# A decoder layer on eight cores: x loaded by tokens, queries by tile for the first sequence, one-scalar norms, other orders

### What does this kernel compute?

```python
def attn(x):                                   # self attention without weights
    s = einsum('bid,bjd->bij', x, x)
    return einsum('bij,bjd->bid', softmax(s, axis=1), x)      # softmax over the rows
def xattn(q, k, v, mask):                      # 77 keys of ctx, 16 heads of width 16
    Q, K, V = heads(q @ w_q.T), heads(k @ w_k.T), heads(v @ w_v.T)
    s = where(mask, -1e9, Q @ K.T / 4)
    return merge(softmax(s) @ V) @ w_o.T + b_o
def ffn(x):                                    # all 256 tokens are also routed to the heavy part
    ff = lambda x, g, w1, b1, w2, b2: gelu(rms_norm(x, g) @ w1 + b1) @ w2 + b2
    return ff(x, *light) + ff(x, *heavy)       # hidden widths 128 and 1024
x = layernorm(x + attn(x))
x = layernorm(x + xattn(x, ctx, ctx, mask))
x = layernorm(x + ffn(x))
```

### What does the change do?

`xs` is no longer made by transposes (`turn_x`) and copies (`copy_x`): it is a further input, loaded in two DMAs of 256 KB each on ScalarE's queue, behind the second half of the first xT, which moves there from SyncE's queue. The warm-up has 7 products. The first sequence's x1T and queries are made for each tile (three parts in all, two of 128 tokens and one of 256, in banks 4, 7 and 4), and the units of stage B go tile by tile, both head groups of a tile in turn. The norms of stages A and B are `scalar_tensor_tensor` with one scalar and a broadcast operand in place of `tensor_scalar` with two scalars. All five streams have another order of calls; cut here to stage A and the beginning of B.

```diff
-WARM_UP = 10
+WARM_UP = 7
...
 CTX_BANKS = (7, 6, 7, 6)
-X_BANKS = (4, 5)
 KV_BANK = 5
-TURN_BANK = 4
+TURN_BANKS = (4, 7, 4)
+QUERIES = TOK * GROUPS + GROUPS
 T_BANK = 5
 PV_BANK = 7
...
-    block, j = divmod(u, TOK)
-    b, gr = divmod(block, GROUPS)
+    t, gr = divmod(u, GROUPS)
+    b, j = divmod(t, TOK)
...
+        def turn_part(i):
+
+            return (0, slice(i * P, (i + 1) * P), P) if i < TOK else (1, slice(0, SEQ), SEQ)
+
+        def turned(i):
+            return psum[:, TURN_BANKS[i], 0:DT * turn_part(i)[2]].rearrange("p (a c) -> p a c", a=DT)
+
+        def query_part(i):
+
+            part, gr = divmod(i, GROUPS)
+            return part, gr, turn_part(part)
+
+        def query_out(i):
+            part, _, (_, _, n) = query_part(i)
+            return psum[:, TURN_BANKS[part], 0:n]
 
 
         xt_loaded = [sem(f"xt_loaded{d}") for d in range(DT)]
         xt_last_loaded = sem("xt_last_loaded")
-        x_turned, x_copied = sem("x_turned"), sem("x_copied")
+        x_loaded = [sem(f"x_loaded{b}") for b in range(SEQS)]
...
-            for d in range(DT):
-                sp.dma_start(xT[:, 0, d], x_t[:, 0, d]).then_inc(xt_loaded[d], 16)
+            sp.dma_start(xT[:, 0, 0], x_t[:, 0, 0]).then_inc(xt_loaded[0], 16)
...
 
+            act.dma_start(xT[:, 0, 1], x_t[:, 0, 1]).then_inc(xt_loaded[1], 16)
+            act.dma_start(xs[:, 0], x_tok[:, 0]).then_inc(x_loaded[0], 16)
+            act.dma_start(xs[:, 1], x_tok[:, 1]).then_inc(x_loaded[1], 16)
...
-            def copy_x(b):
-                act.wait_ge(x_turned, b + 1)
-                s_.activation(xs[:, b].rearrange("p j d -> p (j d)"), psum[:, X_BANKS[b], :], ACT.Copy).then_inc(x_copied, 1)
-
             def a_scale(t):
                 b, j = divmod(t, TOK)
-                act.wait_ge(x_copied, b + 1)
+                act.wait_ge(x_loaded[b], 16)
...
-            def copy_x1t(b):
-                act.wait_ge(x1_turned, TOK * (b + 1))
-                s_.activation(x1T[:, b], turned, ACT.Copy).then_inc(x1t_copied, 1)
-
-            def copy_q(k):
-                b, gr = divmod(k, GROUPS)
-                act.wait_ge(q_done, k + 1)
-                s_.activation(qT[:, b, gr], query_out, ACT.Copy).then_inc(q_copied, 1)
+            def copy_x1t(i):
+                b, cols, _ = turn_part(i)
+                act.wait_ge(x1_turned, i + 1 if i < TOK else TILES)
+                s_.activation(x1T[:, b, :, cols], turned(i), ACT.Copy).then_inc(x1t_copied, 1)
+
+            def copy_q(i):
+                _, gr, (b, cols, _) = query_part(i)
+                act.wait_ge(q_done, i + 1)
+                s_.activation(qT[:, b, gr, cols], query_out(i), ACT.Copy).then_inc(q_copied, 1)
...
             a_exponentials(0)
-            copy_x(0)
             a_exponentials(1)
             a_scale(0)
             a_scale(1)
             a_exponentials(2)
-            copy_x(1)
             a_exponentials(3)
             a_scale(2)
             a_scale(3)
             copy_k()
             copy_x1t(0)
+            copy_q(0)
+            copy_x1t(1)
+            copy_q(1)
             copy_v(0)
-            copy_q(0)
-            copy_q(1)
+            copy_q(2)
+            copy_x1t(2)
+            exponentials(0)
+            copy_q(3)
+            copy_v(1)
+            exponentials(1)
+            copy_q(4)
             high_w1(0, 0)
-            copy_v(1)
             high_w1(1, 0)
-            copy_x1t(1)
-            exponentials(0)
-            exponentials(1)
-            copy_q(2)
...
             def a_norm(t):
                 dve.wait_ge(a_rstd, t + 1)
-                v.tensor_scalar(x1[:, t], resid[:, t], mean_var[:, A, t, 0:1], rstd[:, A, t:t + 1],
-                                ALU.subtract, ALU.mult).then_inc(x1_ready, 1)
+                v.scalar_tensor_tensor(x1[:, t], resid[:, t], mean_var[:, A, t, 0:1], rstd[:, A, t:t + 1].to_broadcast([P, D]),
+                                       ALU.subtract, ALU.mult).then_inc(x1_ready, 1)
...
             a_residual(0)
+            a_inverse(3)
             a_statistics(0)
-            a_inverse(3)
             a_moment(0)
             a_residual(1)
+            a_norm(0)
             a_statistics(1)
+            a_residual(2)
             a_moment(1)
-            a_norm(0)
+            a_statistics(2)
+            a_moment(2)
             a_norm(1)
-            a_residual(2)
             a_residual(3)
-            a_statistics(2)
+            a_norm(2)
             a_statistics(3)
-            a_moment(2)
             a_moment(3)
-            a_norm(2)
+            mask_scores(0)
             a_norm(3)
-            mask_scores(0)
             row_maxima(0)
             mask_scores(1)
             row_maxima(1)
             mask_scores(2)
+            sum_rows(0)
             row_maxima(2)
             mask_scores(3)
-            sum_rows(0)
+            sum_rows(1)
             row_maxima(3)
-            sum_rows(1)
             mask_scores(4)
-            inverse_rows(0)
...
-            def turn_x(b):
-                if b == 0:
-                    pe.wait_ge(ident_ready, 2)
-                    for d in range(DT):
-                        pe.wait_ge(xt_loaded[d], 16)
-                else:
-                    pe.wait_ge(xt_last_loaded, 16)
-                for j in range(TOK):
-                    for d in range(DT):
-                        e = t_.transpose(psum[:, X_BANKS[b], j * D + d * P:j * D + (d + 1) * P],
-                                         xT[:, b, d, j * P:(j + 1) * P], ident[:, :])
-                e.then_inc(x_turned, 1)
-
...
             def turn_x1(t):
                 b, j = divmod(t, TOK)
+                i = min(t, TOK)
                 pe.wait_ge(x1_ready, t + 1)
                 if t == 0:
                     pe.wait_ge(ident_ready, 2)
-                    pe.wait_ge(x_copied, 1)
-                if b > 0:
-                    pe.wait_ge(q_copied, GROUPS * b)
+                elif t < TOK:
+                    pe.wait_ge(a_added, TOK + t)
+                else:
+                    pe.wait_ge(q_copied, GROUPS)
+                at = 0 if t < TOK else j * P
                 for d in range(DT):
-                    e = t_.transpose(turned[:, d, j * P:(j + 1) * P], x1[:, t, d * P:(d + 1) * P], ident[:, :])
+                    e = t_.transpose(turned(i)[:, d, at:at + P], x1[:, t, d * P:(d + 1) * P], ident[:, :])
                 e.then_inc(x1_turned, 1)
 
-            def query(k):
-                b, gr = divmod(k, GROUPS)
-                if k == 0:
+            def query(i):
+                part, gr, (b, cols, _) = query_part(i)
+                if i == 0:
                     pe.wait_ge(wq_loaded, 16)
-                pe.wait_ge(x1t_copied, b + 1)
+                pe.wait_ge(x1t_copied, part + 1)
                 if gr > 0:
-                    pe.wait_ge(q_copied, k)
+                    pe.wait_ge(q_copied, i)
                 for d in range(DT):
-                    e = t_.matmul(query_out, wT[:, 0, d, gr * P:(gr + 1) * P], x1T[:, b, d],
+                    e = t_.matmul(query_out(i), wT[:, 0, d, gr * P:(gr + 1) * P], x1T[:, b, d, cols],
...
             def score(u):
                 b, gr, j = unit(u)
-                pe.wait_ge(q_copied, GROUPS * b + gr + 1)
+                pe.wait_ge(q_copied, u + 1 if b == 0 else TOK * GROUPS + gr + 1)
...
             a_score(0)
-            turn_x(0)
             a_score(1)
             a_score(2)
-            turn_x(1)
             a_score(3)
             a_context(0)
             a_context(1)
             project_k()
             a_context(2)
+            turn_x1(0)
             a_context(3)
-            turn_x1(0)
+            query(0)
+            project_v(0)
+            score(0)
             turn_x1(1)
-            project_v(0)
-            query(0)
-            score(0)
             query(1)
+            query(2)
             score(1)
-            project_v(1)
-            score(2)
             turn_x1(2)
             turn_x1(3)
+            query(3)
+            score(2)
+            project_v(1)
+            query(4)
             score(3)
-            query(2)
             turn_probs(0)
+            query(5)
             score(4)
             turn_probs(1)
-            query(3)
```

More of the change, by code:

```diff
@@ L54 @@
 CTX_BANKS = (7, 6, 7, 6)
-X_BANKS = (4, 5)
 KV_BANK = 5
-TURN_BANK = 4
+TURN_BANKS = (4, 7, 4)
+QUERIES = TOK * GROUPS + GROUPS
 T_BANK = 5
 PV_BANK = 7
+OUT_BANKS = (4, 4, 4, 4)
 XN_BANKS = ((2, 3), (5, 4))
-UP_BANKS = (0, 1, 2, 6)
+UP_BANKS = [(0, 1, 2, 6)[n % 4] for n in range(SEQS * FC)]
 DOWN_BANKS = (3, 3, 7, 5)
@@ L73, in unit, with decoder_layer @@
 def unit(u):
-    block, j = divmod(u, TOK)
-    b, gr = divmod(block, GROUPS)
+    t, gr = divmod(u, GROUPS)
+    b, j = divmod(t, TOK)
     return b, gr, j
-def decoder_layer(nc, x_t, ctx_t, w_att, rows, consts, mask, w1, w2, out):
+def decoder_layer(nc, x_t, x_tok, ctx_t, w_att, rows, consts, mask, w1, w2, out):
     with ExitStack() as stack:
```

(132 more changed lines are left out.)

114 lines of the change are left out of this document (56 added, 58 removed).

### What does the profiler show before the change?

The page is one execution under the profiler, slowest core; times in us unless marked ns, Lnnn a source line. Parts: engine busy times, 40 slices in busy tenths (PEclk is TensorE's granted clock), DMA queues, the critical chain, the costliest instruction groups (busy, mean ns, idle before and its releaser), DMA issues.

```text
span 75.0 us, 1462 instructions; the slowest of 8 cores (73.9 to 75.0 us)
## 1 busy us (share of the span) xinstructions
PE 67.2 (90%) x482; PEld 54.1 (72%) x482; DVE 50.9 (68%) x126; ACT 46.5 (62%) x112; POOL 41.5 (55%) x63
## 2 busy tenths in 40 slices
PE   5999999997979899898897999999999999999600
PEld 2368889774648566356653899999899999999500
DVE  0002349787999999979999826796990797742850
ACT  6101895252469999958899999966544736682000
POOL 5000003829388899994989994686996025310230
PEclk9999999999999999999999999999999999999999
DMA  0949999998400000000000000000000000300012
GB/s 1 254 116 247 227 272 228 264 338 315 196 25 7 7 0 0 0 0 9 0 0 13 0 0 0 0 0 0 0 9 0 0 0 4 122 23 0 0 50 90
DMA packets 2923, 5.28 MB, mean 70 GB/s; under 512 B 996, under 2 KB 1764, under 8 KB 2660
## 3 DMA queue, kind: packets, MB, share of 16 engines
q1 hardware_dynamic: 2916, 5.19, 24.9%
HBM read 4.64 MB, written 0.52 MB: 69 GB/s over the span
## 4 chain that ended last, share of the span: by engine, by line
PE 63%; DVE 21%; ACT 6%; issue 4%; POOLq 1%; POOL 1%; ACTq 0%
PE psum L1028 17%; PE psum L1037 16%; DVE probs L622 7%; PE psum L1068 6%; DVE row_max L629 6%; PE psum L857 6%; PE psum L881 5%; DVE row_sum L634 4%; PE psum L992 2%; ACT pT L433 2%; PE psum L969 2%; ACT expd L427 2%; PE psum L966 2%; PE psum L891 1%; PE psum L926 1%
## 5 line engine op out<-in xcount | busy, mean ns | idle before, releaser
L473 ACT ACTIVATE psum<-psum,consts_c 128x256 f32<-128x256 f32 x18 | 8.1, 448 | 6.2 <-PE psum L1028 6.2
L294 POOL TENSOR_TENSOR probs<-probs,row_max 128x616 f32<-128x616 f32 x8 | 9.7, 1216 | 3.4 <-DVE row_max L629 3.3
L1037 PE MATMUL psum<-w_h,hid_h 128*128 128x256 f32 x36 | 10.8, 299 | 0.0
L695 DVE TENSOR_TENSOR hid_l<-psum,hid_h 128x256 fp32r<-128x256 f32 x18 | 7.4, 419 | 4.9 <-ACT hid_h L479 4.8
L1028 PE MATMUL psum<-xn_h,w_h 128*128 128x256 f32 x36 | 10.2, 284 | 0.0
L1037 PE MATMUL psum<-w_l,hid_h 128*128 128x256 f32 x36 | 10.2, 282 | 0.0
L1028 PE MATMUL psum<-xn_l,w_h 128*128 128x256 f32 x36 | 10.2, 282 | 0.0
L1028 PE MATMUL psum<-xn_h,w_l 128*128 128x256 f32 x36 | 10.1, 280 | 0.0
L1037 PE MATMUL psum<-w_h,hid_l 128*128 128x256 f32 x36 | 10.1, 280 | 0.0
L283 POOL TENSOR_TENSOR rstd<-mean_var,neg_half 128x1 f32<-128x1 f32 x4 | 2.2, 552 | 12.1 <-DVE mean_var L607 12.0
L307 POOL TENSOR_TENSOR rstd<-mean_var,neg_half 128x1 f32<-128x1 f32 x4 | 2.3, 565 | 10.1 <-DVE mean_var L711 10.1
(11 more groups left out here) (93 smaller groups left out, 172.3 us busy)
## 6 DMA issues: line engine op xcount, KB each, us to landing
w_f<-w SPq DMA_DIRECT2D x2, 1152.0 KB, 14.7
wT<-w_att SPq DMA_DIRECT2D x4, 256.0 KB, 6.5
out<-resid SPq DMA_DIRECT2D x4, 128.0 KB, 1.7
rows_b<-rows SPq DMA_DIRECT2D x1, 384.0 KB, 10.8
xT<-x_t SPq DMA_DIRECT2D x2, 128.0 KB, 2.4
xT<-x_t SPq DMA_DIRECT2D x1, 256.0 KB, 3.9
ctxT<-ctx_t SPq DMA_DIRECT2D x1, 256.0 KB, 4.6
v_turn_rest<-v_f SPq DMA_DIRECT2D x4, 6.5 KB
```

Source lines behind the costliest of these rows:

```text
L294: g.tensor_tensor(part, part, row_max[:, u].unsqueeze(2).to_broadcast([P, GH, KEYS]), ALU.subtract).then_inc(shifted, 1)
L473: s_.activation(up_out(n), up_out(n), ACT.Gelu, bias=consts_c[:, c:c + 1]).then_inc(gelu_done, 1)
L695: v.tensor_tensor(hid_l[:, n % RING], up_out(n), hid_h[:, n % RING].bitcast(F32), ALU.subtract).then_inc(hid_low, 1)
L1037: e = t_.matmul(down_out(TOK * b + j), h[:, s, j * P:(j + 1) * P], w[:, c], start=(f == 0 and (b > 0 or j == 0) and h is hid_h and w is w2_h),
```

### What were the times without the change?

| | |
|---|---|
| time, median of 3 | 76.73 us |
| the profiled execution's own time | 76.79 us |
| its span (slowest core, core 1) | 75.0 us |
| spans of the 8 cores | 73.9 to 75.0 us |
| granted TensorE clock, mean per core | 0.986 to 0.999 |
| busy: TensorE, VectorE, ScalarE, GpSimd | 67.2, 50.9, 46.5, 41.5 us |
| chain that ended last: TensorE, VectorE, ScalarE | 63%, 21%, 6% |
| bytes moved by DMA | 5.28 MB, 4.64 MB of it read |
| DMA engines busy | from about 2 to about 21 us, then only with small transfers until the end |

### What was predicted before the run?

Chain mostly VectorE from 17.84 to 42.21 us, its work count unchanged, then TensorE full until the last product. Gains 1.1 + 0.9 + 1.2 + 0.1 - 0.5 = 2.8 us, so 73.9 us, between 72.0 and 75.8.

### What happened to the run time?

The kernel now needs 2.2% more time.

The changed kernel takes 78.31 us (median) against 76.75 us for the kernel before in the same rounds: ratio 1.0225, 95% interval 1.0198 to 1.0251. It is slower, with the whole interval above 1; the prediction had said 73.9 us. In some executions of every kernel here several or all cores run at a granted clock near 0.81 behind their start and the kernel takes 83 to 85 us (one of the six of the changed kernel, 84.03 us), so a time is set only beside times at the same clock, and otherwise cores and stretches with a granted clock of 1.00 are compared.

The account below looks back on a forecast made before the run.

Parts of the forecast that it names:

- Start: Before the first scores: seven warm-up products instead of ten save 1.1 us, the two x transposes left out 0.9 us.
- a load of this size took 2.4 us from issue, so it should be there by then: At the warm-up's end, near 3.9 us: the half of x on the second queue has landed; worth 1.3 us at most.
- Queries by tile: Wait for queries before the first scores, 2.3 us: half-size copy and query products, less work ahead, save 1.2 us.
- One-scalar norms: Norms on VectorE: 0.65 us each becomes perhaps 0.5, giving some 0.1 us on the path.
- Handed back in the middle: 17.84 to 42.21 us: smaller query copies, shared banks and weight splits with less time cost about 0.5 us.
- The rival: Extra 512 KB delays loads, key projection and weight casts; ScalarE, VectorE stall 4 us mid-stage: 77.9 us; slower chance 0.10.

### Why was the prediction wrong?

The time went from 76.75 to 78.31 us, by 1.56 us, and the slowest core's span by 1.4 us. The main cause is the added 512 KB of loads: the start, which was to bring 2.0 us, became 0.85 us later on the slowest core (first context product at 10.94 us instead of 10.09). With everything as changed but these loads, and the transposes back, it came at 9.4 us at the latest, still at a granted clock of 1.00. The rest of the change, which was to bring 0.8 us net, cost 0.6 us.

**Start: 1.1 us from the shorter warm-up and 0.9 us from the transposes left out.** The gain exists where the loads allow it. On core 1 the first context product comes at 8.15 us instead of 10.09, 1.94 us earlier: the scores start 1.28 us earlier, and 0.66 us less pass from the first score to the first context product. That this meets the forecast sum is partly luck, as core 1 was the slowest core before; the best core of each profile gained 0.5 us (8.68 to 8.15). The step that failed is "a load of this size took 2.4 us from issue, so it should be there by then". That was the median of two halves that one queue issued 0.45 us apart. Issued together on two queues, and without the added loads, the halves took 2.3 to 3.4 us and the later one landed no earlier than before. Now 512 KB of x by tokens go out behind them as well, and on the slowest core the halves took 3.9 and 4.1 us and landed at 4.67 and 4.86 us, where the warm-up had ended at 3.90. What is late differs from core to core: the first half of xT, the second sequence's xT (2.6 us of waiting on core 6), the key weights (2.2 us on core 4). The kernel before had no wait for a load on TensorE or ScalarE of any core, so its loads had slack that no row of the chain shows; the change spent it. As the time is that of the slowest of eight cores, the first context product went from 10.1 to 10.9 us in it.

The Trainium skill says in "DMA: Bandwidth & Descriptors", section "Queues, rings and completion order", that SyncE and ScalarE each own one ring on each of the same 16 DMA engines, and that an engine takes turns between rows with work. This case agrees: the eight cores moved 170 GB/s each in the mean of the first 8 us with two queues and 167 with one, and the loads of the first queue became slower (the second sequence's xT took 6.6 us instead of 3.9).

Three runs tie the loss to the bytes. The front alone (loads, no transposes, seven warm-up products), put into the kernel before, took 78.23 us at full clock (the kernel before 76.75, on another chip), with the mask load as one more late arrival; the whole change doesn't wait for the mask, so that it takes as long is chance. The changed kernel with x by transposes again stood nowhere more than 0.1 us for a load, and its latest key projection began at 11.4 us instead of 12.7; at the lower clock it took 83.14 us, where the kernel before took 83.26 us on that chip. With the loads and ten warm-up products the latest key projection was still at 12.7 us, and the kernel took 84.3 us there.

A second effect made it worse on two cores. After seven products TensorE stood 0.8 us (core 0) and 0.6 us (core 5) for xT, and then the sixteen score products took 6.39 and 5.67 us instead of about 4.0. Shortest, median and longest product of core 0 in ns, in the changed kernel and with ten warm-up products:

```profile
L875 PE MATMUL psum<-xT x16: 379/634/796, 4.7 to 10.7; 128*128 128x256 f32 x16
L875 PE MATMUL psum<-xT x16: 379/379/483, 4.7 to 8.6; 128*128 128x256 f32 x16
```

Products of 634 ns start 0.43 us apart, those of 379 ns 0.22 us: half the pace. The warm-up's products, 512 columns in 0.43 us, run at 1.2 columns a nanosecond, which is the lower of TensorE's two clock levels (1.2 and 2.4 GHz). The column of the granted clock reads 1.00 all the same, because the trace has no clock record ahead of the first change (at 10.15 us on core 0). In one profile a core fell back later: in the changed kernel with the units by head group again, core 7 stood 1.86 us for xT, and its products took 634 ns again, now with a granted clock of 0.50 in the row (window, length, busy us and count of TensorE, its weight loads, VectorE, ScalarE and GpSimd, granted clock, DMA share, GB/s). Waits of up to 2.6 us on other cores that had reached the full pace did not do this.

```profile
9.00:10.00 1.00, 1.00 (x4) 0.75 (x3) 0.00 (x0) 0.71 (x2) 0.00 (x0) 0.50 1.01 352
```

Over the eight profiles of this case TensorE reached the full pace between 3.6 and 6.9 us on 60 of 64 cores, and at 8.3 to 10.3 us on the four that had stood 0.5 to 0.8 us directly behind the seventh warm-up product. With ten warm-up products core 0 needed 4.1 us from the first score to the first context product, instead of 6.2. The Trainium skill tells of this in "TensorE: Matmul & The Clock Gate", Part 1, as a clock gate that holds the lower clock by default and that activity releases. The trace agrees: the pause at the end of the shortened warm-up cost more than the pause.

**Queries by tile: 1.2 us.** The size was about right and the path was wrong. The first masking came 1.4 us sooner behind the first context product (6.9 against 8.4 us). But from the first context product to the first up product VectorE was busy for 29.06 of 31.91 us before, and the change takes no work from it: the last norm of stage A merely stands behind the first masking instead of ahead of it, and takes 0.92 us there. With only the queries by tile, the order of stage A and the new norms put into the kernel before, that stretch was 31.6 us instead of 31.9, so 1.4 us earlier scores were worth 0.3 us. I had counted an earlier start of the stage as an earlier end, without asking whether the engine that bounds the stage had less to do.

**One-scalar norms: 0.1 us.** Wrong in sign. The rows by form, mean ns of one: 595, 627 and 538 before for the norms of stage A, of the normed input and of stage B; after

```profile
L685 DVE SCALAR_TENSOR_TENSOR xn<-resid_b,mean_var,rstd 128x256 f32<-128x256 f32 x4 | 2.8, 706 | 0.3 <-POOL rstd L315 0.3
L694 DVE SCALAR_TENSOR_TENSOR x<-resid_b,mean_var,rstd 128x256 f32<-128x256 f32 x4 | 2.6, 656 | 0.0
L628 DVE SCALAR_TENSOR_TENSOR x<-resid,mean_var,rstd 128x256 f32<-128x256 f32 x4 | 2.5, 626 | 0.5 <-POOL rstd L299 0.4
...
L733 DVE TENSOR_SCALAR resid<-resid_c,mean_var,rstd 128x256 f32<-128x256 f32 x4 | 1.6, 397 | 0.4 <-POOL rstd L323 0.4
```

they are 79, 118 and 31 ns longer (in the order of these rows), about 0.9 us over all twelve, 0.7 of it on VectorE between the first context product and the first up product. The two-scalar norm of the last stage, left as it was, took 397 ns (401 before). One by one the twelve fall into two halves in either form. The six beside which no large GpSimd operation ran, or one for less than 0.3 us, took 372 to 412 ns before and 443 to 486 after; the six beside a longer stretch of one (splits of weights, additions of biases, spreading of keys, the limit for the mask) took 657 to 873 and 616 to 956. So the form costs about 70 ns each, and such a neighbour goes with some 380 ns more in the mean, in either form.

**Handed back in the middle: 0.5 us.** At full clock the stretch up to the first up product is 0.7 us longer than with only the queries by tile, stage A's order and the norms, and the feed-forward to the end another 0.1 us. With the front of before and all the rest of the change the kernel took 83.82 us against 83.05 us. How much of this the unit order costs and how much the five new orders isn't shown: undoing the unit order with a mixture of old and new calls put ScalarE into the chain and made the stretch 1.2 us longer still. One piece stands in the chain of core 0: the norm of the second tile's normed input.

```profile
39.59 0.73 POOL rstd L315
...
40.34 0.95 DVE xn L685
...
41.33 0.44 PE psum L1015 x2
```

It runs beside GpSimd's split of w2 there and takes 0.95 us (0.94 by its own row); with the later orders of before it took 0.48 us and wasn't in the chain. So up to 0.46 of the 0.7 us may lie in it, an estimate from these rows that no run tried. Further ahead the trace shows that the first output projection comes 2.0 us behind the start of the last masking instead of 0.1, as the first head group is now complete only with the third unit: its output was normalised at 32.11 us, 14.2 us behind the first masking, where before that was at 30.39 us, 11.9 us behind it.

**The rival.** The prediction named the 512 KB as the strongest way to a slower kernel and priced it at 77.9 us, with a chance of 0.10. The bytes were the cause, but the path was another: beside the key projection the very first scores waited, the weight casts did not show, and there was no stall of 4 us in the middle (from the first context product to the first up product 0.4 us came on top). That its 77.9 us lie near the measured 78.31 is luck. Its chance should have been several times higher, since the rows that were read hold one core's loads at one moment.

### What carries over to other kernels?

Before adding bytes to the first microseconds, list every load that is needed there and its slack on every core; a chain without a DMA in it says that no load was waited for, not how much room there was. Time is that of the slowest core, so a change that makes arrivals scatter is paid at the worst arrival. And before counting an earlier start of a stage, add up the busiest engine's work from a fixed point ahead of it: if it is busy for nine tenths of the stretch and its work stays, the earlier start is worth almost nothing.

### What did the runs show of the hardware?

- TensorE ran its first products at half pace (634 ns a product against 379) with a granted clock of 1.00 in the rows. On the four cores that stood 0.5 to 0.8 us directly behind seven warm-up products that pace lasted until 8.3 to 10.3 us, on the other 60 of the eight profiles until 3.6 to 6.9 us.
- A norm of 128x256 on VectorE took 372 to 412 ns with two scalars and 443 to 486 ns with one scalar and a broadcast operand, and 616 to 956 ns in either form beside a large operation on GpSimd.
- The granted clock fell to 0.81 behind the start on all eight cores in the profiles of the two kernels with x by transposes and all else or nearly all else as changed (83.14 and 83.82 us), and in other runs on some cores only. In the run with queries by tile, stage A's order and the norms alone, six cores were at 0.83 on average and cores 6 and 7 at 1.00, in the same die as cores 4 and 5. "TensorE: Matmul & The Clock Gate" of the Trainium skill, Part 1, has a peak-current limiter at 13/16 (0.81) of the clock for a whole die. The level agrees with the rows, the whole die doesn't.

```profile
core 4: 80.1 us, clock 0.828
core 5: 81.2 us, clock 0.826
core 6: 74.7 us, clock 1.000
core 7: 74.3 us, clock 0.997
```

- At 0.81 the feed-forward with its end took 36.1 to 36.5 us instead of 32.9 to 33.3. That is worth more than twice what the whole change moved. Whether the scatter of the cores keeps the clock up, as the front alone (spans 1.7 us apart, three runs of four near 78.2 us on a chip where the kernel before took 83.26 us) suggests, wasn't tried; the kernel before kept a clock of 0.986 or more with spans within 1.1 us in its own profile.
